# A two-layer decoder: the output projection of self-attention and the preparation of the first cross-attention's keys and values in one stage

### What is the reference?

```python
def _L0_attn_ref(x, ...):                      # 16 heads of 16, softmax over 1024 tokens
    ...
    out = out.transpose(0, 2, 1, 3).reshape(Bx, Nx, C)
    return out @ proj_w + proj_b

def _L0_xattn_ref(query, context, Wq, Wk, Wv, Wo):   # 16 heads of 64, 4 kv heads, 77 context rows
    q = (query @ Wq.T).reshape(B, Tq, N_HEADS, HEAD_DIM).transpose(0, 2, 1, 3)
    k = (context @ Wk.T).reshape(B, Tkv, N_KV_HEADS, HEAD_DIM).transpose(0, 2, 1, 3)
    v = (context @ Wv.T).reshape(B, Tkv, N_KV_HEADS, HEAD_DIM).transpose(0, 2, 1, 3)
    ...
    scores = jnp.einsum('bhqd,bhkd->bhqk', q, k) / scale
    attn = jax.nn.softmax(scores, axis=-1)
    out = jnp.einsum('bhqk,bhkd->bhqd', attn, v)
    ...
    return out @ Wo.T

x = _layernorm(x + _L0_attn_ref(x, ...), axis=-1)
x = _layernorm(x + _L0_xattn_ref(x, ctx_1024, L0_xattn_Wq, L0_xattn_Wk, L0_xattn_Wv, L0_xattn_Wo), axis=-1)
x = _layernorm(x + _L0_ffn_ref(x, ...), axis=-1)
x = _layernorm(x + _L1_attn_ref(x, ...), axis=-1)
x = _layernorm(x + _L1_xattn_ref(x, ctx_1024, ctx_1024, L1_xattn_w_concat), axis=-1)
x = _layernorm(x + _L1_ffn_ref(x, ...), axis=-1)
```

### What was edited?

`attention_out` now also does the preparation, in the same block. Its loads are issued behind those of the projection. The context's projection runs after group 0, and the 16 steps for the heads are split into four parts of four: each part stands on TensorE between the transposes and the projection of the next group, on VectorE ahead of the next group's residual (the last part between the last group's statistics and its normalisation), and on ScalarE behind the next group's copy of the transposed input. PSUM is shared out anew: two banks instead of four for the projection, two instead of four for the value blocks. `c_xs` has two halves, so that a group is staged earlier, and the loops are written out. The store to DRAM and the loads back are issued by SyncE of this block, and only TensorE waits for them, in the cross-attention's block, after the scores of its first token tile. The removed preparation (all of the branch `if first:`) is cut below, as are most removed lines of `attention_out`.

```diff
@@ -607,11 +607,15 @@
     a.then_inc(s["mv_ready"], 1)
...
+def attention_out(nc, glob, w, scr):
+    BS = B * S
+    LAST = FL - (FB - 1) * P
     with ExitStack() as stack:
         c = Ctx(nc, stack)
...
+        keys, vals = glob["e_keys"], glob["e_vals"]
+        xs = c.sb("c_xs", [P, 2, GT, D])
         xT = c.sb("c_xT", [P, KD, GW])
         pw = c.sb("c_pw", [P, KD, D])
         pb = c.sb("c_pb", [P, D])
@@ -619,71 +623,191 @@
         st6 = c.sb("c_st6", [P, GT, 6])
         mv = c.sb("c_mv", [P, GT, 2])
         rstd = c.sb("c_rstd", [P, GT])
+        cT = c.sb("e_cT", [P, KD, BS])
+        wk = c.sb("e_wk", [P, KD, D])
+        wv = c.sb("e_wv", [P, KD, D])
+        wq = c.sb("e_wq", [P, KH, D])
+        wo = c.sb("e_wo", [P, KH, D])
+        kvT = c.sb("e_kvT", [P, 2, KD, BS])
+        vstage = c.sb("e_vstage", [S, B, NH, D])
         tb = c.ps("c_tb", [P, 2, 512])
...
+        acc = c.ps("c_acc", [P, 2, 512])
+        mb = c.ps("e_mb", [P, 2, 512])
+        vb = c.ps("e_vb", [P, 2, 512])
         names = ["loaded", "xs_ready", "tb_ready", "tb_done", "acc_ready", "acc_done", "mv_ready", "rstd_ready"]
         s = dict(zip(names, c.sems(*["c_" + n for n in names])))
+        kv_loaded, w_loaded, kv_ready, kv_done, m_ready, m_done, o_ready, o_done, stored = c.sems(
+            *["ep_" + n for n in ("kv_loaded", "w_loaded", "kv_ready", "kv_done", "m_ready", "m_done", "o_ready",
+                                  "o_done", "stored")])
+        back = glob["e_vals_back"]
         X, ident = glob["X"], glob["ident"]
+        STEPS = 2 * KH
+        PART = STEPS // G
+        def head(j):
+            rt, half = j // 2, j % 2
+            return 8 * (rt // 4) + rt % 4 + 4 * half
         with nc.Block() as block:
             @block.sync
             def _(sp):
                 c.clear_others(sp)
                 sp.dma_start(pw[:], w["proj_w"].rearrange("(k p) n -> p k n", p=P)).then_inc(s["loaded"], 16)
                 sp.dma_start(pb[:], w["proj_b"].to_broadcast([P, D])).then_inc(s["loaded"], 16)
+                sp.dma_start(cT[:], w["ctxT"].rearrange("(k p) n -> p k n", p=P)).then_inc(kv_loaded, 16)
+                for dst, name in ((wk, "WkT"), (wv, "WvT")):
+                    sp.dma_start(dst[:], w[name].rearrange("(k p) n -> p k n", p=P)).then_inc(kv_loaded, 16)
+                for dst, name in ((wq, "WqR"), (wo, "WoR")):
+                    sp.dma_start(dst[:], w[name].rearrange("(k p) n -> p k n", p=P)).then_inc(w_loaded, 16)
+                sp.wait_ge(o_done, STEPS)
+                sp.dma_start(scr["vals"].rearrange("b (h s) d -> s b h d", s=S), vstage[:]).then_inc(stored, 16)
+                sp.wait_ge(stored, 16)
+                for b in range(B):
+                    sp.dma_start(vals[:, b, 0:FB - 1], scr["vals"][b, 0:(FB - 1) * P]
+                                 .rearrange("(k p) d -> p k d", p=P)).then_inc(back, 16)
+                    sp.dma_start(vals[0:LAST, b, FB - 1], scr["vals"][b, (FB - 1) * P:FL]).then_inc(back, 16)
             @block.gpsimd
             def _(pool):
                 def stage(g):
...
+                    if g >= 2:
+                        pool.wait_ge(s["tb_ready"], KD * (g - 1))
                     for st in range(GT):
...
+                        a = pool.tensor_copy(xs[:, g % 2, st].rearrange("p (h d) -> p h d", d=HD),
+                                             glob["ATT"][:, g // 2 * NH:(g // 2 + 1) * NH, g % 2 * GT + st])
                     a.then_inc(s["xs_ready"], 1)
                 stage(0)
                 stage(1)
...
+                for g in range(G):
+                    if g + 2 < G:
+                        stage(g + 2)
                     rstd_group(pool, s, g + 1, mv, rstd, glob, GT)
...
             @block.tensor
             def _(pe):
...
+                def turn(g):
+                    pe.wait_ge(s["xs_ready"], g + 1)
+                    for k in range(KD):
+                        if g:
+                            pe.wait_ge(s["tb_done"], KD * (g - 1) + k + 1)
+                        for st in range(GT):
+                            t = pe.transpose(tb[:, k, st * P:st * P + P], xs[:, g % 2, st, k * P:k * P + P], ident[:])
+                        t.then_inc(s["tb_ready"], 1)
+                def project(g):
+                    if g == 0:
+                        pe.wait_ge(s["loaded"], 32)
+                    pe.wait_ge(s["tb_done"], KD * g + KD)
                     for st in range(GT):
...
+                        n = GT * g + st
+                        if n >= 2:
+                            pe.wait_ge(s["acc_done"], n - 1)
                         for k in range(KD):
...
+                            mm = pe.matmul(acc[:, st % 2, 0:D], xT[:, k, st * P:st * P + P], pw[:, k],
                                            start=k == 0, stop=k == KD - 1)
                         mm.then_inc(s["acc_ready"], 1)
+                def context():
+                    pe.wait_ge(kv_loaded, 48)
+                    for kv, wt in enumerate((wk, wv)):
+                        for mt in range(KD):
+                            for k in range(KD):
+                                mm = pe.matmul(mb[:, kv, mt * BS:(mt + 1) * BS], wt[:, k, mt * P:mt * P + P],
+                                               cT[:, k], start=k == 0, stop=k == KD - 1)
+                        mm.then_inc(kv_ready, 1)
+                def heads(part):
+                    if part == 0:
+                        pe.wait_ge(w_loaded, 32)
+                        pe.wait_ge(kv_done, 2)
+                    for j in range(PART * part, PART * part + PART):
+                        rt, half = j // 2, j % 2
+                        rows = slice(64 * half, 64 * half + 64)
+                        tile = head(j) // 8
+                        if j >= 2:
+                            pe.wait_ge(m_done, j - 1)
+                        for k in range(KD):
+                            mm = pe.matmul(mb[:, half, k * BS:(k + 1) * BS], wq[rows, rt, k * P:k * P + P],
+                                           kvT[rows, 0, tile], start=True, stop=True)
+                        mm.then_inc(m_ready, 1)
+                        if j >= 2:
+                            pe.wait_ge(o_done, j - 1)
+                        for b in range(B):
+                            mm = pe.matmul(vb[0:S, half, b * D:(b + 1) * D], kvT[rows, 1, tile, b * S:(b + 1) * S],
+                                           wo[rows, rt], start=True, stop=True)
+                        mm.then_inc(o_ready, 1)
+                turn(0)
+                project(0)
+                context()
+                for g in range(1, G):
+                    turn(g)
+                    heads(g - 1)
+                    project(g)
+                heads(G - 1)
             @block.scalar
             def _(act):
...
+                def copy_x(g):
+                    if g:
+                        act.wait_ge(s["acc_ready"], GT * g)
                     for k in range(KD):
                         act.wait_ge(s["tb_ready"], KD * g + k + 1)
                         act.copy(xT[:, k], tb[:, k]).then_inc(s["tb_done"], 1)
+                def copy_values(part):
+                    for j in range(PART * part, PART * part + PART):
+                        act.wait_ge(o_ready, j + 1)
+                        act.copy(vstage[:, :, head(j)], vb[0:S, j % 2].rearrange("p (b d) -> p b d", b=B))                           .then_inc(o_done, 1)
+                copy_x(0)
+                for g in range(1, G):
+                    copy_x(g)
+                    copy_values(g - 1)
+                copy_values(G - 1)
             @block.vector
             def _(dve):
...
+                def copy_context():
+                    for kv in range(2):
+                        dve.wait_ge(kv_ready, kv + 1)
+                        dve.tensor_copy(kvT[:, kv], mb[:, kv, 0:KD * BS].rearrange("p (k n) -> p k n", k=KD))                           .then_inc(kv_done, 1)
+                def copy_keys(part):
+                    for j in range(PART * part, PART * part + PART):
+                        h = head(j)
+                        dve.wait_ge(m_ready, j + 1)
+                        for k in range(KD):
+                            cp = dve.tensor_copy(keys[:, :, k, h * S:(h + 1) * S],
+                                                 mb[:, j % 2, k * BS:(k + 1) * BS].rearrange("p (b s) -> p b s", b=B))
+                        cp.then_inc(m_done, 1)
+                def residual(g):
                     dve.drain()
                     for st in range(GT):
                         dve.wait_ge(s["acc_ready"], GT * g + st + 1)
...
+                        dve.tensor_tensor(r[:, st], acc[:, st % 2, 0:D], pb[:], ALU.add).then_inc(s["acc_done"], 1)
+                    dve.drain()
+                    dve.tensor_tensor(r[:], r[:], X[:, g * GT:(g + 1) * GT], ALU.add)
                     stats(dve, s, lambda i: r[:, i], st6, mv, GT)
+                def norm(g):
```

(130 more changed lines are left out.)

### What does the profiler show before the change?

One profiled execution on the slowest core, in us unless ns is written; L12 is line 12 of the kernel. 1 busy time (PEld: TensorE's weight loads), 2 busy tenths in 40 slices (PEclk: granted clock), 3 DMA queues, 4 the chain that ended last, 5 costly groups with the idle time before them and its releaser, 6 DMA issues. The chain is left out here.

```text
span 2220.4 us, 25544 instructions
## 1 busy us (share of the span) xinstructions
PE 1966.5 (89%) x8988; PEld 1385.5 (62%) x8988; DVE 1299.6 (59%) x2215; ACT 771.3 (35%) x1379; POOL 288.8 (13%) x280
## 2 busy tenths in 40 slices
PE   7999979999999737998899994999948886999997
PEld 5888944555554434667777772455536664888786
DVE  5445275888886334664533374677755895354453
ACT  4544314666667312223111111544411331222221
POOL 4101000000000100003610041453420000000000
PEclk9999955999999878997999996999978997999999
DMA  6213141334331031003822122000002450000000
GB/s 197 81 56 96 39 58 20 40 48 51 40 40 21 7 97 45 0 0 103 281 82 63 55 70 90 1 1 1 0 8 78 154 166 23 1 10 0 9 10 10
DMA packets 74773, 119.43 MB, mean 54 GB/s; under 512 B 9675, under 2 KB 55435, under 8 KB 74635
## 3 DMA queue, kind: packets, MB, share of 16 engines
q1 hardware_dynamic: 55979, 81.92, 15.3%
q0 software_dynamic: 13072, 31.00, 4.5%
q10 hardware_dynamic: 5616, 5.11, 0.7%
HBM read 90.06 MB, written 27.43 MB: 53 GB/s over the span
## 5 line engine op out<-in xcount | busy, mean ns | idle before, releaser
L530 DVE TENSOR_REDUCE at_mx<-at_s 128x1 f32<-128x512 f32 x512 | 320.6, 682 | 74.0 <-PE at_s L437 73.9
L515 ACT ACTIVATE at_prob<-at_s 128x512 f32<-128x512 f32 x512 | 268.1, 604 | 168.3 <-PE at_s L446 168.1
L2105 PE MATMUL i_hb<-i_h,mlp_w 128*128 128x512 f32 x1280 | 302.9, 399 | 2.3 <-DVE i_h L2215 2.3
L2105 PEld LDWEIGHTS i_hb<-i_h,mlp_w 128*128 128x128 f32 x1280 | 240.4, 190 | 63.8 <-DVE i_full L2237 5.7
L437 PE MATMUL at_s<-at_ks,at_qs 66*128 66x512 f32 x512 | 220.9, 447 | 12.6 <-DMA at_qs<-at_zero 12.6
L446 PE MATMUL at_s<-at_qs,at_ks 66*128 66x512 f32 x512 | 222.6, 442 | 3.1 <-ACT at_prob L515 3.1
L1763 PE MATMUL g_ch<-g_ws,g_hT 128*128 128x512 f32 (+1 forms) x448 | 185.7, 555 | 4.4 <-DVE g_qk L1882 3.2
L446 PEld LDWEIGHTS at_s<-at_qs,at_ks 66*128 66x128 f32 x512 | 101.5, 200 | 112.4 <-ACT at_prob L515 71.2
L183 PE MATMUL qkv_hb<-qkv_xs,qkv_w 128*128 128x512 f32 x576 | 136.0, 396 | 15.2 <-DVE qkv_w L256 13.0
L470 PE MATMUL at_pv<-at_prob,V 128*17 128x512 f32 x1024 | 142.1, 630 | 0.0
L437 PEld LDWEIGHTS at_s<-at_ks,at_qs 66*128 66x128 f32 x512 | 107.1, 210 | 45.1 <-issue 12.8
(11 more groups left out here) (299 smaller groups left out, 2965.0 us busy)
## 6 DMA issues: line engine op xcount, KB each, us to landing
h_share<-in_mlp_shares_dram SPq DMA_DIRECT2D x16, 704.0 KB, 4.0
scr_qk<-qkv_parts SPq DMA_DIRECT2D x16, 512.0 KB, 2.8
at_qs<-scr_qk SPq DMA_DIRECT2D x64, 128.0 KB
at_ks<-scr_qk SPq DMA_DIRECT2D x64, 128.0 KB
f_egu<-in_w_gu_dram SPq DMA_DIRECT2D x8, 704.0 KB
qkv_w<-in_w_dram POOLq DMA_DIRECT2D x5, 1024.0 KB, 6.2
X<-in_w_dram SPq DMA_DIRECT2D x5, 1024.0 KB, 6.1
scr_slots_x<-f_zeros SPq DMA_DIRECT2D x39, 128.0 KB, 1.9
```

The costliest lines, as they stand in the source:

```text
L515: act.activation(prob[:, kt % PB, j], s2[:, n % 3], ACT.Exp, scale=float(HD) ** -0.5)\
L530: dve.reduce_max(mx[:, i % SB, u // 2, u % 2:u % 2 + 1], s1[:, n % 3], AX.X).then_inc(s1_done, 1)
L2105: mm = pe.matmul(out, read(lhsT(part)), read(rhs(part)), start=k == 0 and part == 0, stop=k == last and part == 1)
```

### How fast was the old version?

| What | Value |
| --- | --- |
| time, median of 3 (lowest to highest) | 2221.48 us (2209.52 to 2222.58) |
| the profiled execution: its time, its span | 2222.01 us, 2220.4 us |
| PE / DVE / ACT busy, share of the span | 89% / 59% / 35% |
| `attention_out`, from its first wait on DVE to its last normalised tile | 743.2 to 787.4 us |
| preparation, from its first DMA issue to the next block's first instruction | 787.8 to 841.4 us |
| granted TensorE clock, 752 to 768 / 768 to 793 / 793 to 804 | 0.87 / 0.74 / 0.51 |
| granted TensorE clock, 804 to 817 / 817 to 835 / 835 to 850 | 1.00 / 0.61 / 0.56 |

### What was predicted before the run?

Where changed, the kernel was taken as bound by stages running one after another, not by an engine. Second-tile scores near 824 instead of 854.29 take 30 us off, one given back for longer additions: 2192 us, range 2183 to 2204.

### Did it help?

Run time went down by 0.67%.

| | before | changed |
| --- | --- | --- |
| median of 9 runs (lowest) | 2213.79 us (2207.28) | 2199.70 us (2196.91) |
| ratio, 95% interval | | 0.9933 [0.9906, 0.9961] |
| span of the profiled execution | 2220.4 us | 2198.2 us |
| last write of ATT ends | 743.16 us | 732.01 us |
| from there to the store's issue | 75.30 us | 71.60 us |

A forecast was written before the change was run, and what follows sets the result against it.

The forecast's parts named there:

- the loads go under the first group: Preparation: its loads, during which TensorE idled 20.53 us before, are hidden under the projection's first group.
- a group would take 12.5 to 14 us: Projection groups with interleaved head steps: each lengthens from 8.06 us to 12.5 to 14 us.
- keys 2.4 us: VectorE in each group: copying four heads' keys adds 2.4 us (1.18 us for two).
- a start of 1 us: VectorE's additions in each group: a start of about 1 us on top of TensorE's 3.7 us.
- additions at TensorE's 3.7 us: VectorE's additions, with two banks and head steps ahead of the projection: TensorE's pace, 3.7 us, instead of 1.42.
- a lower clock one microsecond in all: Whole path: one microsecond of the 30 us gain given back for longer additions at a lower clock.
- The strongest way to the other side: Groups: head steps serialise, half clock makes 20 us each, loads delay the projection's; 2222 us or more; no separate chance.
- the next block would open at 801 and have its first scores under the store: Cross-attention: block opens at 801, first tile's scores run under store and load back, TensorE leaves its wait near 824.
- store and load back take 12.4 and about 10 us: Values' way to DRAM and back: store 12.4 us again, load back about 10 us.
- what follows is unchanged: From the second tile's score matmuls on: no change in time.
- over 1% had the larger chance: Whole kernel: chance 0.74 of faster by over 1%, 0.23 within 1%, 0.03 slower by over 1%.

### Why was the prediction right in direction and range, and wrong about how much?

The main cause of the outcome: the change should have taken 30 us out of the stretch between the end of self-attention (its last write of ATT) and the second tile's scores, and took out 9.6 (111.13 to 101.49 us). About 13.6 us of the rest went into the groups (store issued 71.6 us after the heads' end, forecast 58), where TensorE ran at half clock behind each idle stretch, and 6.9 us into a block that could not end (29.9 us from there to those scores, forecast 23). With TensorE projecting each group ahead of the head steps, and SyncE's wait for the store and the loads back moved into the next block, the stretch is 81.6 us, 29.5 us less than before and 19.9 less than with the change alone, of which 1.7 are chance, in group 0 ahead of both edits.

**That the loads go under the first group: right.** The preparation used to begin with TensorE idle for 20.53 us; in the changed kernel the context's projection follows group 0 at once and the head steps wait 1.63 us, for VectorE's copy of it. Group 0 with the context ended 18.4 us after the heads' end, forecast 19.

**That a group would take 12.5 to 14 us: wrong, 17.2 us.** This was the step that failed by most. The terms were priced at full clock (keys 2.4 us, a start of 1 us, additions at TensorE's 3.7 us). But the order leaves TensorE idle for 3.98 us in the middle of each part, since it fills both key banks and VectorE is then at statistics and normalisation; behind that gap the granted clock was 0.50, the projection took 5.90 us instead of 3.71, and VectorE waited at every step. With 3.4 us of useless matmuls in the gap and nothing else changed, the group took 12.99 us at a clock of 1.00, and the three groups behind group 0 took 40.5 us (forecast 39) instead of 53.5. So the sum was about right at full clock, and the clock was the omission. I had given a lower clock one microsecond in all; it was 4.2 and 4.5 for the two groups that were filled. The first of the three was 4.3 us shorter in that run without any fill, which is luck: in the changed kernel its low clock came behind a wait of only 1.63 us, and no run settles what decides it. The strongest way to the other side did name it ("the clock stays near half there so that a group costs 20 us"), and it came half true: the large loads did not delay the projection, which began 5.0 us after the heads' end, against 7.0 before. With TensorE projecting ahead of the head steps the groups took 10.9 and 13.4 us, and the last, with two parts of head steps, 18.0.

**That the next block would open at 801 and have its first scores under the store: wrong.** The next block's first copy started at 820.0, 16.4 us after the store's issue at 803.6, as SyncE sat in the block until the store had landed (12.1 us) and the loads back were issued (another 3.6 us), and a block ends for nobody before all engines have left it. Taking a wait off TensorE moves nothing while SyncE, which the same block holds, must still wait. With the wait and the loads back in the next block's list, that block opened 0.8 us after the store's issue and this part fell from 29.9 to 23.1 us. The wait itself can't go: the Trainium skill, "DMA: Bandwidth & Descriptors", "Two DMAs through the same engine are not ordered", says that the issuing engine has to wait on the first transfer's semaphore before it issues the dependent one. No run here left it out; which block holds it is what counted.

**That store and load back take 12.4 and about 10 us: right.** 12.42 us (803.61 to 816.03), and 10.35 us where the load back was on the path.

**That what follows is unchanged: right.** 1366.1 and 1364.7 us from the second tile's scores to the end.

**The time.** 2192 us was forecast and 2199.7 measured, inside 2183 to 2204, with a gain of 14.1 us on the medians, not 29.5, and 0.67% where over 1% had the larger chance. That the range held it was luck in part. The median of before had come from three runs, and over nine it is 2213.8 instead of 2221.5; the same gain of 29.5 us from there would have been 2184, and a range of the same width around it would have ended at 2196. The stretch's 9.6 us lie inside the interval of the kernel's gain (0.39 to 0.94% of 2213.8, 8.6 to 20.8 us). Whether the other 4.5 us of the medians are chance or a higher clock somewhere later, these runs don't settle.

### What carries over to other kernels?

When work is interleaved to fill gaps, follow TensorE, whose clock was at half behind its idle stretches here: see where, in the new order, it runs out of buffers and has to wait for the slower engine, and price what stands behind that gap at half clock, since it may have moved from under the critical chain onto it. To hide a transfer behind the next stage, put every instruction that waits for it into the next stage, that of the issuing engine too; a block ends with its last engine. And compare single spans only after subtracting what unchanged stages differ by.

### What did the runs show that I had not expected?

Matmuls whose result nobody reads made the kernel faster: 3.39 us of them in a gap of 4 us brought a group from 17.2 to 12.99 us, and twice as many gave back 2.4 of these 4.2 (15.39 us), since they outlasted the gap.

The same instructions behind group 0 took 13.30, 13.97, 17.30 and 17.60 us in four executions, and the unchanged self-attention stage ended anywhere between 729.8 and 743.3 us. Both go with when the granted clock rose. But no single length of gap decides it here. Behind the gap of 3.98 us the four key matmuls took 1.39 us. Behind one of 1.98 us, at the end of the changed kernel's groups, they took 0.79 us, and the last value matmuls, 1.4 us later, ran at half clock (1.91 us instead of 1.02); behind a gap of the same length in the run with 3.4 us of fill they did not (1.02 us). And in the changed kernel the clock was at 0.50 from 750 to 757 us, behind a wait of only 1.63 us for the context's keys and with the low clock of the loads' wait (0.57 from 732 to 744) not long past.

The old order with the clock held up was as fast as the new one: the three groups behind group 0 took 40.5 us with the head steps ahead of the projection and useless matmuls in the gap (granted clock 1.00), and 42.3 us with the projection first and no useless work (0.94, 0.88 and 0.84).
